# A two-layer graph attention kernel: vector work moved off GpSimd, context normed from PSUM, masks by selection, layer 1 in pairs

**Trace summary.** One profiled execution on the slowest core, in us unless ns is written; L12 is line 12 of the kernel. 1 busy time (PEld: TensorE's weight loads), 2 busy tenths in 40 slices (PEclk: granted clock), 3 DMA queues, 4 the chain that ended last, 5 costly groups with the idle time before them and its releaser, 6 DMA issues.

```text
span 138.8 us, 1789 instructions; the slowest of 8 cores (135.9 to 138.8 us)
## 1 busy us (share of the span) xinstructions
PE 113.0 (81%) x645; PEld 101.3 (73%) x645; DVE 97.5 (70%) x214; ACT 67.4 (49%) x124; POOL 55.8 (40%) x55
## 2 busy tenths in 40 slices
PE   6899977999999849999999999999999495932000
PEld 6767657997688549999888899999999494811000
DVE  0447799387676964467767335875799979999972
ACT  3223930213598064494555736836463446345830
POOL 1000060770599931402302031022265957966940
PEclk9999999999999995999999999999999999997555
DMA  3999999500000009200000000000000000000146
GB/s 103 172 302 326 380 328 303 151 0 0 0 2 0 0 0 345 113 2 0 0 5 0 0 0 0 0 0 5 0 0 0 0 5 2 0 2 0 49 182 223
DMA packets 4329, 10.41 MB, mean 75 GB/s; under 512 B 608, under 2 KB 2400, under 8 KB 4320
## 3 DMA queue, kind: packets, MB, share of 16 engines
q1 hardware_dynamic: 4320, 10.29, 23.1%
HBM read 8.72 MB, written 1.57 MB: 74 GB/s over the span
## 4 chain that ended last, share of the span: by engine, by line
PE 41%; DVE 32%; ACT 9%; DMA 7%; issue 4%; SPq 2%; POOL 1%; POOLq 1%; DVEq 0%
PE tile L338 9%; PE tile L339 9%; PE tile L340 9%; DMA z<-w_feat_dram 7%; DVE score L757 3%; PE u_bank L338 3%; PE u_bank L340 3%; PE u_bank L339 3%; DVE delta L763 3%; DVE ln_shift L806 3%; DVE w_lo L703 3%; ACT z L580 2%; DVE att_lo L769 2%; ACT m_hi L539 2%; DVE ln_den L798 2%
## 5 line engine op out<-in xcount | busy, mean ns | idle before, releaser
L1023 POOL TENSOR_TENSOR hlin_lo<-hlin,hlin_hi 128x384 fp32r<-128x384 f32 x14 | 13.2, 942 | 45.0 <-ACT hlin_hi L551 45.0
L339 PE MATMUL tile<-ht_lo,w_hi 128*128 128x512 f32 (+1 forms) x72 | 24.2, 337 | 0.0
L340 PE MATMUL tile<-ht_hi,w_lo 128*128 128x512 f32 (+1 forms) x72 | 24.2, 336 | 0.0
L338 PE MATMUL tile<-ht_hi,w_hi 128*128 128x512 f32 (+1 forms) x72 | 24.2, 336 | 0.0
L338 PE MATMUL tile<-w_hi,ht_hi 128*128 128x384 f32 x48 | 17.2, 358 | 4.1 <-DVE m_lo L709 2.5
L551 ACT ACTIVATE hlin_hi<-hlin 128x384 fp32r<-128x384 f32 x16 | 8.4, 525 | 19.3 <-DVE hlin L726 19.3
L339 PE MATMUL tile<-w_lo,ht_hi 128*128 128x384 f32 x48 | 16.8, 350 | 0.0
L340 PE MATMUL tile<-w_hi,ht_lo 128*128 128x384 f32 x48 | 16.7, 348 | 0.0
L338 PE MATMUL u_bank<-m_hi,ht_hi 128*128 128x256 f32 x48 | 14.1, 293 | 1.6 <-DVE m_lo L716 1.6
L340 PEld LDWEIGHTS tile<-ht_hi,w_lo 128*128 128x128 f32 x72 | 13.6, 189 | 1.4
L339 PEld LDWEIGHTS tile<-ht_lo,w_hi 128*128 128x128 f32 x72 | 13.6, 189 | 1.2
(11 more groups left out here) (84 smaller groups left out, 269.8 us busy)
## 6 DMA issues: line engine op xcount, KB each, us to landing
residual<-x_tok_dram SPq DMA_DIRECT2D x2, 768.0 KB, 6.9
z<-w_feat_dram SPq DMA_DIRECT2D x6, 192.0 KB, 6.7
residual<-w_feat_dram SPq DMA_DIRECT2D x2, 576.0 KB, 14.8
adj<-adj_pair_dram SPq DMA_DIRECT2D x2, 512.0 KB, 11.7
x_in<-x_feat_dram SPq DMA_DIRECT2D x3, 256.0 KB, 5.8
x_in<-x_feat_dram SPq DMA_DIRECT2D x1, 768.0 KB, 12.2
out_dram<-residual SPq DMA_DIRECT2D x2, 384.0 KB, 2.4
out_dram<-residual SPq DMA_DIRECT2D x4, 192.0 KB, 1.9
```

Of the source, the lines that this page charges most:

```text
L338: nc.tensor.matmul(dst, lhs_hi, rhs_hi, start=first, stop=False)
L339: nc.tensor.matmul(dst, lhs_hi, rhs_lo, start=False, stop=False)
L340: return nc.tensor.matmul(dst, lhs_lo, rhs_hi, start=False, stop=last)
L1023: nc.gpsimd.tensor_tensor(hlin_lo[:, b, 0:H], hlin[:, b, :], hlin_hi[:, b, 0:H].bitcast(F32), ALU.subtract).then_inc(hlin_lo_done, 1)
```

**Old kernel.**

| | before |
|---|---|
| time, median of 3 runs | 139.61 us |
| span of the profiled execution (core 5, the slowest) | 138.8 us |
| spans of the 8 cores | 135.9 to 138.8 us |
| PE, PEld busy | 113.0, 101.3 us |
| DVE busy | 97.5 us |
| ACT busy | 67.4 us |
| POOL busy | 55.8 us |

**Reference program.**

```python
# x: (64, 128, 384), adj: (64, 128, 128) of zeros and ones; two layers, H = 384
for l in range(2):
    m_left  = einsum('bsh,oh->bso', h, W_left[l]);  m_right = einsum('bsh,oh->bso', h, W_right[l])
    u_left  = einsum('bih,bjh->bij', h, m_left) / sqrt(H)
    u_right = einsum('bih,bjh->bij', h, m_right) / sqrt(H)
    u = u_left * adj_tri + u_left * diag_mask + u_right * swapaxes(adj_tri, 1, 2)   # adj_tri = triu(adj, 1)
    e = exp(u) * adj
    attention = e / (sum(e, axis=2) + 1e-10)
    ctx = attention @ (einsum('bsh,oh->bso', h, W_lin[l]) + b_lin[l])
    h = relu((ctx - mean) / (std(ddof=1) + 1e-3) * ln_a[l] + ln_b[l])
out = layernorm(x + h)
```

**Modification.** GpSimd keeps memsets and the square-root powers alone. The low parts of hlin, of group 1's input and of layer 1's weights, and the gain, offset and residual work of layer 1's ends, are on VectorE. The mask of the scores is made by a predicated copy into the adjacency, and the two sides of the scores are merged by a predicated copy in PSUM, followed by one multiplication. The context is not copied out and scaled by its row sum: the layer norm is taken from PSUM, with the row sum folded into the norm's epsilon. Layer 1's bias enters the product as one more matmul against a row of constants. Layer 1 is worked in four steps of two batches, of which the scores of the last two batches are handled singly. Semaphores of drained tiles are kept per bank, and the orders of all engines are laid out anew (VectorE's is cut to its end here).

```diff
 def tile_order():
...
+    order = [("m", 0, t) for t in range(SIDES * HC)] + [("lin", k) for k in range(4)]
+    order += [("m", 1, t) for t in range(SIDES * HC)]
+    order += [("lin", 4), ("ht", 0, 0), ("lin", 5), ("ht", 0, 1), ("ht", 0, 2), ("lin", 6), ("lin", 7)]
+    for n in range(NG, STEPS):
+        late = [("ht", 1, c) for c in range(HC)] if n == 3 else []
+        order += late[0:1] + [("half", n, 0)] + late[1:2] + [("half", n, 1)] + late[2:3]
+        order += [("half", n, 2), ("lin", 4 + 2 * n), ("lin", 5 + 2 * n)]
...
+            def linear(k):
...
+                if layer == 1:
+                    nc.tensor.matmul(place(key)[:, 0:H], pick_rows[:], bias_rows[:], start=True, stop=False)
...
+            def context(k):
...
+                if C_BANKS <= k < LAYER1 + C_BANKS:
+                    pe.wait_ge(normalised, k - C_BANKS + 1)
+                elif k >= LAYER1 + C_BANKS:
+                    pe.wait_ge(centred_done, k - LAYER1 - C_BANKS + 1)
...
-            def context_out(n, b):
-                act.wait_ge(row_scale_done, row_step(n, b))
-                nc.scalar.activation(z[n % 2][:, b, :], c_bank[b % C_BANKS][:, 0:H], ACT.Copy,
-                                     scale=row_scale[:, b:b + 1]).then_inc(z_done, 1)
...
+            def normalise(k):
+                act.wait_ge(ln_shift_done, span_of(k) + 1)
+                nc.scalar.activation(z[group(k)][:, place_in_group(k), :], c_bank[k % C_BANKS][:, 0:H],
+                                     ACT.Identity, bias=ln_shift[:, k:k + 1], scale=ln_scale[:, k:k + 1])\
+                  .then_inc(normalised, 1)
...
+            def second_x_low(c):
+                dve.wait_ge(x1_hi_done, c + 1)
+                nc.vector.tensor_tensor(ht_lo[1][:, c], x_in[1][:, c], ht_hi[1][:, c].bitcast(F32),
+                                        ALU.subtract).then_inc(x1_lo_done, 1)
+
+            def second_weights_low(kind):
+                dve.wait_ge(w1_hi_done, kind + 1)
+                nc.vector.tensor_tensor(w_lo[:, 1, kind], raw_w[1][kind], w_hi[:, 1, kind].bitcast(F32),
+                                        ALU.subtract).then_inc(w1_lo_done, 1)
...
+            def gates(g):
...
+                nc.vector.copy_predicated(
+                    adj[g][:, RIGHT], triangles[:, LEFT].bitcast(U32).unsqueeze(1).to_broadcast([P, G, S]),
+                    adj[g][:, LEFT]).then_inc(gate_done, 1)
...
+            def hlin_low(k):
+                b, key = place_in_group(k), ("lin", k)
+                dve.wait_ge(hlin_hi_done, k + 1)
+                if k < LAYER1:
+                    nc.vector.tensor_tensor(hlin_lo[:, b, 0:H], hlin[:, b, :], hlin_hi[:, b, 0:H].bitcast(F32),
+                                            ALU.subtract).then_inc(hlin_lo_done, 1)
...
+            def merge_sides(s):
+
+                k0, k1 = SPANS[s]
+                dve.wait_ge(u_full, k1)
+                u = span_place(s)
+                nc.vector.copy_predicated(
+                    u[:, :, LEFT], triangles[:, RIGHT].bitcast(U32).unsqueeze(1).to_broadcast([P, k1 - k0, S]),
+                    u[:, :, RIGHT]).then_inc(sides_merged, 1)
+
+            def gate_scores(s):
...
+                nc.vector.tensor_tensor(score[:, slots(s)], span_place(s)[:, :, LEFT],
+                                        adj[group(SPANS[s][0])][:, RIGHT, slots(s)], ALU.mult)\
+                  .then_inc(score_done, 1)
...
+            def ln_stats(k):
+
+                dve.wait_ge(c_full, k + 1)
+                nc.vector.bn_stats(stats[:, k, :], c_bank[k % C_BANKS][:, 0:H]).then_inc(stats_done, 1)
+                nc.vector.tensor_scalar(row_eps[:, k:k + 1], c_bank[k % C_BANKS][:, H:H + 1],
+                                        LN_EPS, LN_EPS * SUM_EPS, ALU.mult, ALU.add).then_inc(row_eps_done, 1)
...
+            def centre(k):
...
+                nc.vector.scalar_tensor_tensor(out=z[group(k)][:, place_in_group(k)],
+                                               in0=c_bank[k % C_BANKS][:, 0:H],
+                                               scalar=moments[:, k, 0:1], in1=gain[:],
+                                               op0=ALU.subtract, op1=ALU.mult).then_inc(centred_done, 1)
...
+            scale_offset(14)
+            out_statistics(13)
+            relu_residual(14)
+            out_variance(6)
+            ln_scales(8)
+            out_statistics(14)
+            centre(15)
+            out_shifts(6)
+            scale_offset(15)
+            out_variance(7)
+            relu_residual(15)
+            out_statistics(15)
+            out_shifts(7)
+            out_variance(8)
+            late_output(15)
```

More of the change, by code:

```diff
@@ L42 @@
 DMA = 16
[L44 to L80, removed]
@@ L85 @@
[L85 to L90, removed]
-def tile_order():
[L98 to L106, removed]
+assert NG == 2 and L == 2 and G == 4
@@ new lines, in group, with place_in_group, step_layer, step_group @@
+def group(k):
+    return k // G % NG
+def place_in_group(k):
+    return k % G
+def step_layer(n):
+    return 0 if n < NG else 1
+def step_group(n):
+    return n if n < NG else (n - NG) // 2
+def step_tokens(n):
+    return slice(0, TOK) if n < NG else slice((n - NG) % 2 * PAIR, ((n - NG) % 2 + 1) * PAIR)
+SPANS = [(k, k + 2) for k in range(0, BATCHES - 2, 2)] + [(BATCHES - 2, BATCHES - 1), (BATCHES - 1, BATCHES)]
+OUT_SPANS = [s for s, (k0, k1) in enumerate(SPANS) if k0 >= LAYER1]
+def span_of(k):
+    return [s for s, (k0, k1) in enumerate(SPANS) if k0 <= k < k1][0]
@@ new lines, in u_bank_of, with scores_before @@
+def u_bank_of(k):
+    return k // 2 % 2 if k < BATCHES - 2 else k - (BATCHES - 2)
+def scores_before(k):
+    same = [span_of(j) for j in range(k) if u_bank_of(j) == u_bank_of(k) and span_of(j) != span_of(k)]
+    return max(same) + 1 if same else 0
+def tile_order():
+    order = [("m", 0, t) for t in range(SIDES * HC)] + [("lin", k) for k in range(4)]
[5 more added lines that the diff above has]
+        order += [("half", n, 2), ("lin", 4 + 2 * n), ("lin", 5 + 2 * n)]
@@ L111, with in_ring @@
 TILE_NUMBER = {key: i for i, key in enumerate(TILES)}
+def in_ring(key):
+    return not (key[:2] == ("m", 0) and key[2] >= HC)
 def tile_bank(key):
-    if key[:2] == ("m", 0) and key[2] >= HC:
+    if not in_ring(key):
         return TILE_BANKS + key[2] - HC
[L118 to L123, removed]
+    return sum(in_ring(k) for k in TILES[:TILE_NUMBER[key]]) % TILE_BANKS
 TILE_BANK = {key: tile_bank(key) for key in TILES}
 def tiles_before(key):
-    i = TILE_NUMBER[key]
-    same = [j for j in range(i) if TILE_BANK[TILES[j]] == TILE_BANK[key]]
-    return same[-1] + 1 if same else 0
+    return sum(TILE_BANK[k] == TILE_BANK[key] for k in TILES[:TILE_NUMBER[key]])
+M_TILES = [key for key in TILES if key[0] in ("m", "half")]
+M_NUMBER = {key: i for i, key in enumerate(M_TILES)}
 def build(nc, x_tok, x_feat, adj_pair, w_feat, b_lin, ln_feat, gain_in, offset_in, identity_in,
@@ L343, in bank_free @@
                 if tiles_before(key) > 0:
[L344 to L363, removed]
+                    pe.wait_ge(tile_drained[TILE_BANK[key]], tiles_before(key))
             def project_first():
@@ L394, in project_half @@
+            def project_half(n, oc):
+                key, tokens = ("half", n, oc), step_tokens(n)
+                hi, lo = ht_hi[step_group(n)], ht_lo[step_group(n)]
+                bank_free(key)
+                if n == NG and oc == 0:
+                    pe.wait_ge(w1_lo_done, KINDS)
                 for side in (LEFT, RIGHT):
                     for hc in range(HC):
+                        if oc == 0 and side == LEFT and n in (2, 4):
+                            drained_after(pe, ("ht", step_group(n), hc))
@@ L513, in _ @@
-            linear(n, 2)
-            scores(n, 2)
-            scores(n, 3)
-            linear(n, 3)
-            context(n, 2)
-            context(n, 3)
+            project_first()
+            for t in range(HC, SIDES * HC):
+                project(0, t)
+            linear(0)
+            linear(1)
+            scores(0, 0)
+            scores(1)
+            scores(2)
+            scores(3)
+            linear(2)
+            linear(3)
+            project(1, 0)
+            project(1, 1)
@@ new lines, in _ @@
+            context(0)
+            context(1)
+            project(1, 2)
+            context(2)
+            project(1, 3)
+            context(3)
+            project(1, 4)
+            project(1, 5)
+            linear(4)
+            transpose(0, 0)
+            linear(5)
+            scores(4, 1)
+            scores(5)
+            transpose(0, 1)
+            scores(6)
+            scores(7)
+            transpose(0, 2)
+            linear(6)
+            linear(7)
+            project_half(2, 0)
@@ new lines, in _ @@
+            project_half(2, 1)
+            context(4)
+            context(5)
+            project_half(2, 2)
+            context(6)
+            linear(8)
+            context(7)
+            linear(9)
```

(289 more changed lines are left out.)

859 lines of the change are left out of this document (267 added, 592 removed).

**After the run.** The kernel now needs 7.8% less time.

The changed kernel takes 128.88 us (median of 4 runs, 128.07 to 129.39) against 139.46 us before; the ratio is 0.9225, 95% interval 0.9171 to 0.9278. Some executions of a kernel run several per cent slower than the rest, whatever the kernel; ratios and their intervals leave these out, so where a median holds one the ratio decides.

The account below looks back on a forecast made before the run. TensorE was taken to bound the kernel up to about 100 us, VectorE after. 139.6 us less 6 (TensorE idle), plus 1.8 (new work), less 2 (tail) gave 133.4; shorter early waits made it 132.5, range 128 to 138 us.

Parts of the forecast that it names:

- GpSimd stretches VectorE; about 10 us come back: From 100 us on, VectorE's operations looked stretched by GpSimd's work; VectorE was to shed some 10 us of that.
- VectorE's sum stays near 105 us: Over the whole kernel, VectorE's inherited work and its savings about cancel, leaving some 105 us, spread over the kernel.
- TensorE gains 6 us of idle time and pays 1.8 us for new work: TensorE's idle 6.8 us between 100 and 126 us mostly goes (-6); divided projections and bias row add 1.8 us.
- The early stages gain and lose about equally: Early stages were to net nothing; shorter early waits of TensorE might give 1 us more.
- The tail loses 2 us: Behind TensorE's end, the context copy, a GpSimd gain and offset pass and stretched operations go: -2 us.
- The other side, 1 us lost in each of eight batch pairs: VectorE's new long layer 0 work could sit ahead of what TensorE awaits, giving 141 us; chance of slower 0.08.

Follow-up runs that it names:

- the first placing: Kernel before with all of GpSimd's data work except the powers put on VectorE, TensorE's old order kept, third weight's low part made late; 147.04 us, ratio 1.0523.
- the mended move: Kernel before with GpSimd's data work on VectorE, TensorE's old order, layer 1's third weight's low part made three places earlier in VectorE's order; 138.67 us, ratio 0.9929.

**Why the prediction was right.**

The forecast was 132.5 us, 128 to 138, faster; measured were 128.88 us. The direction and the mechanism held, but three sizes were off, and the time came out 0.9 us above the lower end of the range, one execution at 128.07 us: nearly a miss. Medians of 8 cores part the gain, with what was forecast beside it. "Columns" are those that TensorE's products stream, 224,352 in both kernels.

| part | forecast | measured |
|---|---|---|
| up to 130,000 columns left | 0, perhaps -1 | -3.7 (54.6 to 50.9 us) |
| from there to 30,000 left, where layer 1's divided projections and bias products lie | +1.8 | +2.3 |
| the last 30,000 columns | -6 | -6.3 |
| behind TensorE's end | -2 | -2.5 (12.3 to 9.8 us) |

**The main cause.** In the kernel before, GpSimd was busy for 55.8 us, nearly all of it with instructions that read SBUF. A VectorE instruction with both inputs in SBUF that started inside one was held until that one was through: a 128-column multiplication took 887 ns where it takes 286 ns after the change. With GpSimd's data work narrowed to a few columns, in the old order, the kernel took 131.24 us instead of 139.69, and VectorE was busy for 81.1 instead of 97.5 us. With spare instructions put on GpSimd in the changed kernel, read by nobody, it took 134.35 us and VectorE 102.3 instead of 91.7 us. So that cause is shown in both directions. It is only half of the outcome, because the work taken off GpSimd has to be done: with it moved to VectorE and TensorE's old order kept, the kernel took 138.67 us, only 1.0 us less than the kernel before. TensorE's last product ended at 116.8 us, about as early as in the changed kernel (116.3), yet 19.3 us followed it in place of 9.8. That is the 9.8 us between this kernel and the changed one. The new arrangement does more of the ends of layer 1 beside TensorE's work: VectorE has 6.6 us of work left when TensorE ends, instead of 14.1. Which part of the arrangement does it was not shown, nor that the undivided layout could not be placed better.

**GpSimd stretches VectorE; about 10 us come back.** Right in kind, too small. Over the trace of the profiled core, each instruction's time above the shortest of its own line and form sums to 19.4 us before and 2.3 us after. I had looked at the last stage alone; the largest single ones are in layer 0: the small instructions ln_den and ln_shift, of 4 columns each, took 2.64 and 2.33 us behind GpSimd's differences of the second weights (where 2 columns take 0.16 us in the changed kernel). That delayed the low part m_lo, and TensorE waited 2.5 us for it.

**VectorE's sum stays near 105 us.** It was 91.7 us. That is the term that was mis-sized: 17 us came back instead of 10, and the savings (masks by selection, one multiplication, no bias addition in layer 1) were counted at 4 us while undoing them added 5.8 us. What was inherited was sized well: with the work moved and nothing else, VectorE was busy for 99.8 us, so some 20 us of work came in where 17 us of holding went, against 21 forecast. A pair of layer 1 was forecast at 10 us of VectorE beside 13 of TensorE; it takes 10.6 to 11.5 beside 13.2. The inherited low parts cost 0.55 us each, not the 0.47 I estimated.

**TensorE gains 6 us of idle time and pays 1.8 us for new work.** Both hold by the table above. TensorE was idle for 6.8 of the 26 us read for the forecast (core 5), and for 1.6 of the last 26.5 us after the change (core 4). The 2.3 us that the stretch with the new work lost include 0.7 us of waiting, so the divided projections and bias products come to some 1.6 us. (From the pieces as read, 0.23 us becoming twice 0.12, the projections give +0.5 us and not +0.4.)

**The early stages gain and lose about equally.** This is the step that failed: they gained 3.7 us. The hold-ups cost TensorE the 2.5 us wait just named, on every core. On four of the 8 cores the granted clock fell to half right behind it (on core 5 from 51.7 to 55.1 us, after the wait from 47.9 to 50.4 us), which is 0.91 over 42 to 62 us and some 1.6 us more; the other four had a like dip only at 108 to 112 us. After the change TensorE was busy without a break from 14 to 62 us. The clock as a whole did not help: the granted clock was 0.81 from 13.8 to 28.8 us in the changed kernel and full there before, and the gain of 3.7 us stands after that loss.

**The tail loses 2 us.** It lost 2.5 us (12.3 to 9.8). Of the reasons given, the GpSimd passes and the stretching are worth 0.7 us there: with GpSimd's work narrowed in the old kernel the tail went from 12.3 to 11.6 us. The missing copy of the context was not tested apart. The tail is 9.8 us as well when the first group of layer 1 is worked undivided (130.41 us), and 9.7 when the savings on VectorE are undone (128.93 us), so neither makes it. What is left is the order, the pairs of the last group, the norm taken from PSUM and the drained counts kept per bank; no run parts them.

**The other side, 1 us lost in each of eight batch pairs.** VectorE's new work ahead of what TensorE waits for did not hold TensorE in the change, which has no wait from 14 to 62 us, but it is a real danger: with one weight difference of 1.35 us placed behind the scores' work of the unit before, TensorE sat 4.6 us and the moved kernel took 147.04 instead of 138.67 us.

**What to carry to other kernels.**

Compare each VectorE form's mean with its shortest instance: where they differ and its inputs are in SBUF, look for a GpSimd instruction running over it, and count that time as a price of GpSimd's work. Before moving such work to VectorE, lay out where it will sit: the move alone gained 1.0 us here, the move with a new order 10.6 us. Look at what VectorE has left when TensorE ends: 14.1 us of work gave a tail of 19.3 us, 6.6 us one of 9.8. And read the granted clock before taking two equal times for equal: undoing VectorE's savings left the time the same (128.93 and 128.88 us) while TensorE waited 2.1 us more and its clock was higher.

**What the runs showed of the hardware.**

- Very small instructions are held as long as large ones: in the changed kernel ln_den over 2 columns took 158 ns alone and, with spare GpSimd multiplications of 384 columns added, up to 960 ns. Two inputs in SBUF are not needed for it: the ln_den of 4 columns that took 2.64 us in the kernel before reads one.
- Where GpSimd's data work was narrowed, fills on GpSimd were added at the start. They held VectorE's cast of 128x512 (0.97 to 4.05 us instead of 0.43) but not its subtraction with two SBUF inputs (0.69 us as ever). The Trainium skill, "SBUF — State Buffer", section "Who interferes with whom", says that two SBUF inputs contend with GpSimd instructions that read SBUF and not with one that only writes it, and that casts can enter a mode in which they contend. The trace agrees with both.
- GpSimd's powers hold up VectorE little: 10.9 us of GpSimd time are left in the change, and all its stretching comes to 2.3 us at most.
- On core 4 of the changed kernel the granted clock was 0.81 from 13.8 to 28.8 us, with TensorE busy for all of it, and 0.81 to 0.84 on all 8 cores from 14 to 24 us. It was lowered there too, 0.82 to 0.86, with GpSimd's work narrowed, with it moved in the first placing and with the spare load; it was 1.00 in the kernel before, in the mended move, with layer 1's first group undivided and with the savings undone, though TensorE was about as busy there. Those three variants ran on other chips than the three lowered ones. No run tells whether the kernel or the chip decides that.
